# Second projection's bias: from a matmul of ones to an addition on GpSimd into the residual rows

## Chip, cores and metric

One core of one Trainium2 chip runs the kernel. The metric is the device time of one execution in microseconds (us), less is better. The engines are named as the profile names them: PE is TensorE (PEld its weight loads), DVE VectorE, ACT ScalarE, POOL GpSimd, SP SyncE, which here issues every DMA.

## What is computed

A small vision tower for 128 images of 12 channels, 224 x 224 pixels. Patches of 16 x 16 are summed per channel, and the 12 sums of a patch times a 12 x 192 matrix give a token: 196 tokens of width 192 for each image. Attention (12 heads of 16, causal, with ReLU in place of softmax) on the normalised tokens is added to them, which gives the residual rows h. Then comes the part that the change touches:

```python
patch_out = gelu(patch_tokens @ fc1_w.T + fc1_b) @ fc2_w.T + fc2_b
h = h + concatenate([cls_out, patch_out], axis=1)
```

Here patch_tokens are the normalised rows of h. The first 6 tokens of each image get cls_out instead, from a routed pair of experts without fc2_b. fc2_b has 192 numbers, the same for every token.

## The kernel before, in words

The 25088 tokens (128 x 196) are 49 blocks of 512, four tiles of 128 in each. A block goes through: patch sums, first normalisation, attention (by image, in 768 slots of one head pair each), second projection into h2_tok (the residual rows, a ring of three blocks), second normalisation into xhat, fc1 with GELU in six chunks of 128 hidden units, fc2 in four tiles.

The order of the work is written out by hand. Every engine walks over the same slot numbers s from -38 to the end and does in each what constants at the top (offsets from the block's first slot, lines 52 to 65) put there: a block begins every 15 or 16 slots. Each engine has one queue that is worked in order, and waits on semaphores for what it needs from others, so an engine may be several slots ahead of another.

What the change and the prediction touch:

- **fc2(b, i)**, lines 865 to 879, PE, at offsets 46, 48, 53, 56 of block b + 1 (FC2_SLOTS): the product of a tile's hidden rows with w2. Hidden rows and w2 are each held as f16 pairs of a high and a low part, so there are 6 x 3 = 18 matmuls of 192 columns. Ahead of them stands one with ones_pad (ones in rows 0 and 32) as weights and b2_stack (b2 x 64 as a high and a low part in rows 0 and 32) as moving operand, which opens the sum in PSUM with the bias. In the trace its name is f_ps<-b_stack,ones_pad. Most matmuls go through the helper in line 705.
- **residual(b, i)**, lines 1118 to 1124, DVE, one slot after fc2's second and fourth tile: o_tok = f_ps / 64 + h2_tok for two tiles. SP stores o_tok of a block (line 453) once both halves are there.
- **split_weights**, lines 1027 to 1044, DVE at slot -12: waits for the nine weight transfers that SP issues at slot -20 (load_weights, lines 423 to 430) and splits w1, w2 and b2. Behind it in DVE's queue are patch sums of the first blocks.
- **POOL's queue**, lines 540 to 555: in each slot it does in this order chunk m's hid_low (hid = gelu - hid, low part of a hidden chunk, line 537, six slots behind that chunk's fc1), u_split (line 495 and 497, u_tok: the patch sums as f16 pairs, offset -19), normal_p (lines 504 to 517, offset -15), normal_h (lines 524 to 531, offset 32) and halve (line 484: the two halves of half a tile of x are added, 6 of 8 half tiles, from offset -38 on in steps of two). DVE sums what POOL has halved three slots later, in patch_sums (line 1081). PE's transposes of u_tok (line 800) stand at offset -18.
- **class rows**, lines 455 to 462: at offset 34 SP waits for xhat and issues, for each piece of class rows in the block, one transfer of rows of xhat to cx and one of h2_tok to ch, 4 to 8 transfers in a block, all on semaphore cls_out. h2_tok must keep its value until they have read it.
- **x_ring**: six half tiles of x; SP loads a new one (line 409) when the sum of the one in its place is done.

Of the kernel before, what the change touches and what calls it, by code (L numbers as in the profile page):

```python
# [7 lines left out]
F32 = mybir.dt.float32  # L8
# [9 lines left out]
EMB = 192  # L18
# [6 lines left out]
TP = 128  # L25
# [33 lines left out]
V_SLOT, AV_SLOT = 5, 8  # L59
G_LEAD = 3  # L60
HEADS_SLOT, A_SLOT, WEIGHTS_SLOT = -20, -14, -12
FC1_BANK = (0, 1, 0, 0, 1, 0)
GATE_SLOTS = (792, 796, 802, 810, 813)
NORM_SLOT, EXP_SLOT = 803, 811
# [134 lines left out]
def vit_tower_kernel(nc, d, out):  # L199
    with ExitStack() as ctx:  # L200
        def sb(name, shape, dt):
            return ctx.enter_context(nc.sbuf_tensor(name, shape, dt))
# [22 lines left out]
        neg_lo = sb("neg_lo", [128, 1], F32)  # L225
        spread = sb("spread", [NCH, 64], F32)
        bias_row = sb("bias_row", [1, 64], F32)
        ones_pad = sb("ones_pad", [128, TP], F16)
        minus_half = sb("minus_half", [128, NT], F32)


# [11 lines left out]
        w2_hi = sb("w2_hi", [128, MT, EMB], F16)  # L243
        w2_lo = sb("w2_lo", [128, MT, EMB], F16)
        b1 = sb("b1", [128, MT], F32)
        b2_raw = sb("b2_raw", [64, EMB], F32)
        b2_stack = sb("b2_stack", [128, EMB], F16)
        b2_tmp = sb("b2_tmp", [64, EMB], F16)


        x_ring = sb("x_ring", [128, RING, HCH * PIX], F32)
# [120 lines left out]
        hid_set = sem("hid_set")  # L372
        fc2_full = sem("fc2_full")
        o_set = sem("o_set")
        out_done = [sem("out_done0"), sem("out_done1")]
        cls_out = sem("cls_out")
        cls_w_in = sem("cls_w_in")
# [14 lines left out]
        CH_BANKS = (g_ps, k1_ps)  # L392
        ATTN = 6
        CONSTS = 5
        WEIGHTS = 9
        HEADS_DONE, A_DONE = 20, 26

        block = ctx.enter_context(nc.Block())
# [2 lines left out]
        @block.sync  # L401
        def _(sp):
            def load_x(n):

                if n >= RING:
                    act = by_act(n - RING)
                    sp.wait_ge(x_summed if act else x_pooled, halves_before(n - RING + 1, act))
                src = d["x"][(n // 2) * TP:(n // 2 + 1) * TP, (n % 2) * HCH * PIX:(n % 2 + 1) * HCH * PIX]
                sp.dma_start(x_ring[:, n % RING, :], src).then_inc(x_in[n % RING], 16)

            for dst, src in ((c_raw[:, :], d["cw"]), (spread[:, :], d["spread"]), (bias_row[:, :], d["bias_row"]),
                             (b_attn, d["b_attn"]), (wa_raw[:, 0, :], d["wa_t"][0:128, :]),
                             (wa_raw[0:64, 1, :], d["wa_t"][128:EMB, :])):
                sp.dma_start(dst, src).then_inc(attn_in, 16)
            for n in range(2):
                load_x(n)
            for dst, src in ((ident16[:, :], d["ident16"]), (ident32[:, :], d["ident32"]), (head_sel[:, :], d["head_sel"]),
                             (mask_k0[:, :], d["mask_k0"]), (neg_lo[:, :], d["neg_lo"])):
                sp.dma_start(dst, src).then_inc(const_in, 16)
            for n in range(2, RING):  # L420
                load_x(n)

            def load_weights():

                for dst, src in ((w1_raw[:, 0, :], d["w1_t"][0:128, :]), (w1_raw[0:64, 1, :], d["w1_t"][0:64, :]),
                                 (w1_raw[64:128, 1, :], d["w1_t"][128:EMB, :]), (w1_raw[:, 2, :], d["w1_t"][64:EMB, :]),
                                 (w2_raw[:, :, :], d["w2_t"].rearrange("(m p) n -> p m n", p=128)),
                                 (b1[:, :], d["b1"]), (b2_raw[0:1, :], d["b2"]), (b2_raw[32:33, :], d["b2"]),
                                 (ones_pad[:, :], d["ones_pad"])):
                    sp.dma_start(dst, src).then_inc(wts_in, 16)  # L430

            def load_class_weights():

                sp.wait_ge(x_pooled, halves_before(NHALF, False))
                sp.wait_ge(x_summed, halves_before(NHALF, True))
                for dst, src in ((a_in[:, 0, :], d["a_in_t"][0:EH, :]), (a_in[:, 1, :], d["a_in_t"][EH:EMB, :]),
                                 (a_out_early[:, :, :], d["a_out_t"][0:HID // 2, :].rearrange("(m p) n -> p m n", p=128)),
                                 (a_out_late[:, :, :], d["a_out_t"][HID // 2:HID, :].rearrange("(m p) n -> p m n", p=128)),
                                 (b_in[:, :], d["b_in"]), (bal[:, :], d["bal"].partition_broadcast(128)),
                                 (b_out[:, :, :], d["b_out"].partition_broadcast(128).rearrange("p (a e) -> p a e", e=EMB))):  # L440
                    sp.dma_start(dst, src).then_inc(cls_w_in, 16)

            for s in range(FIRST_SLOT, LAST_SLOT):
                n = half_at(s, SUM)
                if n is not None and n + RING < NHALF:
                    load_x(n + RING)
                if s == HEADS_SLOT:
                    load_weights()
                blk = fc2_at(s, 2)
                if blk is not None and blk[1] == NT - 1:  # L450
                    b = blk[0]
                    sp.wait_ge(o_set, 2 * b + 2)
                    sp.dma_start(out[b * BT:(b + 1) * BT, :].rearrange("(k p) e -> p k e", p=TP),
                                 o_tok[:, b % 2, :].rearrange("p (k e) -> p k e", k=NT)).then_inc(out_done[b % 2], 16)
                b = block_at(s, XHAT_SLOTS[1] + 1)
                if b is not None:
                    sp.wait_ge(xhat_set, 2 * b + 2)
                    for img, tile, r, first, n in class_rows(b):
                        k = tile % NT
                        sp.dma_start(cx[img:img + 1, first:first + n, :], xhat[r:r + n, k, :]).then_inc(cls_out, 16)  # L460
                        sp.dma_start(ch[img:img + 1, first:first + n, :],
                                     h2_tok[r:r + n, b % H2_RING, k * EMB:(k + 1) * EMB]).then_inc(cls_out, 16)
                if s == GATE_SLOT:
                    sp.wait_ge(h2_full, 2 * NBLK)
                    sp.dma_start(gate_w, d["gate"].partition_broadcast(128).rearrange("p (n e) -> p n e", e=EMB)).then_inc(gate_in, 16)
                if s == first_slot(NBLK - 1) + SUM + 2 * HPB:
                    load_class_weights()

            for i in range(2):
                sp.wait_ge(out_done[i], 16 * ((NBLK + 1 - i) // 2))  # L470
            sp.wait_ge(cand_set, 2 * NCLS)
            sp.dma_start(out.rearrange("(b t) e -> b t e", t=TOK)[:, 0:NCLS, :], c_acc).then_inc(cls_done, 16)
            sp.wait_ge(cls_done, 16)
# [3 lines left out]
        def _(pool):  # L477
# [43 lines left out]
            def normal_h(b):  # L521
# [8 lines left out]
                pool.wait_ge(rstd2_set, b + 1)  # L530
                p.tensor_tensor(shift2[:, :], neg_mean2[:, :], rstd2[:, :], ALU.mult).then_inc(shift2_set, 1)

            def hid_low(n):

                b, m = divmod(n, MT)
                pool.wait_ge(gelu_set, n + 1)
                p.tensor_tensor(hid[:, b % 2, 1, m, :], gelu32[:, n % GELU_RING, :], hid[:, b % 2, 0, m, :],  # L537
                                ALU.subtract).then_inc(hid_set, 1)

            for s in range(FIRST_SLOT, LAST_SLOT):  # L540
# [6 lines left out]
                    normal_p(block_at(s, PN_SLOT))  # L547
                if block_at(s, STAT2_SLOT) is not None:
                    normal_h(block_at(s, STAT2_SLOT))
                n = half_at(s, HALVE)  # L550
                if n is not None and not by_act(n):
                    halve(n)
# [150 lines left out]
        def _(pe):  # L703
# [161 lines left out]
            def fc2(b, i):  # L865
# [5 lines left out]
                elif i % 2 == 0:  # L871
                    pe.wait_ge(o_set, 2 * b + i // 2)
                o = f_ps[1][:, (i % 2) * EMB:(i % 2 + 1) * EMB]
                mm(o, ones_pad[:, :], b2_stack[:, :], stop=False)
                for m in range(MT):
                    for part, w in ((0, w2_hi), (0, w2_lo), (1, w2_hi)):
                        ins = mm(o, hid[:, b % 2, part, m, i * TP:(i + 1) * TP], w[:, m, :], start=False,
                                 stop=m == MT - 1 and part == 1)
                ins.then_inc(fc2_full, 1)

# [80 lines left out]
        def _(dve):  # L961
# [65 lines left out]
            def split_weights():  # L1027
# [8 lines left out]
                step(v.tensor_scalar(w2_hi[:, :, :], w2_raw[:, :, :], WSCALE, None, ALU.mult))  # L1036
                step(v.scalar_tensor_tensor(w2_lo[:, :, :], w2_raw[:, :, :], WSCALE, w2_hi[:, :, :],
                                            ALU.mult, ALU.subtract))
                step(v.memset(b2_stack[:, :], 0.0))
                step(v.tensor_scalar(b2_stack[0:1, :], b2_raw[0:1, :], WSCALE, None, ALU.mult))  # L1040
                step(v.tensor_scalar(b2_tmp[32:33, :], b2_raw[32:33, :], WSCALE, None, ALU.mult))
                step(v.scalar_tensor_tensor(b2_stack[32:33, :], b2_raw[32:33, :], WSCALE, b2_tmp[32:33, :],
                                            ALU.mult, ALU.subtract))
                v.memset(st0[0:1, 0, 0:1], 0.0).then_inc(weights_split, 1)

            def split_g(u):
# [70 lines left out]

            def residual(b, i):
                dve.wait_ge(fc2_full, NT * b + 2 * i + 2)
                if i == 0:  # L1120
                    wait(dve, out_done[b % 2], 16 * (b // 2))
                c = slice(2 * i * EMB, (2 * i + 2) * EMB)
# [160 lines left out]
```

## Time and profile before

| | us |
|---|---|
| median of 3 runs | 1508.53 |
| lowest, highest | 1508.28, 1508.94 |
| the profiled execution, its own time | 1509.63 |
| span of that execution in the trace | 1507.8 |

| engine | busy us | share of the span | instructions |
|---|---|---|---|
| PE | 1378.3 | 91% | 17854 |
| DVE | 1278.2 | 85% | 2751 |
| ACT | 1150.5 | 76% | 3152 |
| POOL | 1089.9 | 72% | 1132 |

The mean granted clock of PE over the span is 0.99 of full. Busy times are unions of an engine's instructions; matmuls are pipelined, so that the mean of one (247 ns for 192 columns) is longer than the distance to the next. A row of a timeline or of the chain starts with its start and its duration in us; "[2.02 <-DVE pooled L1081]" behind a row says that the engine stood idle 2.02 us before it, until that line of that engine had finished. "x19" means that nineteen like instructions are merged.

### The profile page before, as it was taken

The numbers are of one execution on the slowest core, as the hardware profiler recorded it, in microseconds if no ns is written. First come the engines' busy times: TensorE is split into PE (matmuls) and PEld (weight loads), VectorE is DVE, ScalarE is ACT, GpSimd is POOL, SyncE is SP. The second block draws the span as 40 slices with busy tenths as digits, with TensorE's granted clock in tenths as the row PEclk, the third lists the DMA queues.
The fourth block names the chain that finished last, engine by engine and source line by source line (L and its number), as shares of the span: only waits on it lengthen the run. The fifth ranks groups of instructions, "written<-read, shape, count | busy, mean of one in ns | idle before, by whom it ended". The sixth has DMA issues, their size and how long they took to land.

```text
span 1507.8 us, 49039 instructions
## 1 busy us (share of the span) xinstructions
PE 1378.3 (91%) x17854; PEld 1050.5 (70%) x17854; DVE 1278.2 (85%) x2751; ACT 1150.5 (76%) x3152; POOL 1089.9 (72%) x1132
## 2 busy tenths in 40 slices
PE   7277999999999999999999999999999999999998
PEld 3145676777777777777777777777777777777687
DVE  3789998999989989989899999999998989987422
ACT  1247888878888888888888888888888888886531
POOL 4466978878878888787887977888878788753410
PEclk9989999999999999999999999999999999999999
DMA  8677776777777777777777777777777767751100
GB/s 314 224 285 253 246 258 218 254 251 245 250 246 256 262 238 242 257 259 259 230 252 249 249 248 241 254 264 234 247 252 257 264 227 253 252 173 35 54 22 16
DMA packets 89892, 342.70 MB, mean 227 GB/s; under 512 B 9897, under 2 KB 37559, under 8 KB 89336
## 3 DMA queue, kind: packets, MB, share of 16 engines
q1 hardware_dynamic: 89656, 339.56, 66.8%
q8 instruction: 147, 2.41, 0.6%
q14 instruction: 89, 0.73, 0.2%
HBM read 318.48 MB, written 19.86 MB: 224 GB/s over the span
## 4 chain that ended last, share of the span: by engine, by line
PE 51%; DVE 20%; ACT 13%; issue 13%; POOL 1%; DMA 1%; DVEq 0%; SPq 0%; ACTq 0%; POOLq 0%
PE f_ps L705 23%; PE y_ps L705 11%; PE s_ps L705 6%; DVE st L1055 5%; DVE g_stack L1049 4%; PE g_ps L705 4%; DVE pooled L1081 3%; PE k_ps L705 3%; ACT unused L587 3%; DVE st L1061 2%; ACT gelu L574 2%; ACT xhat L671 2%; PE m_ps L705 2%; ACT hid L575 2%; ACT p_stack L653 2%
## 5 line engine op out<-in xcount | busy, mean ns | idle before, releaser
L484 POOL TENSOR_TENSOR x_ring<-x_ring 128x768 f32<-128x768 f32 x294 | 535.0, 1825 | 26.6 <-DMA x_ring<-in_x 26.1
L1055 DVE SCALAR_TENSOR_TENSOR st<-s_ps,mask_k 128x392 f32<-128x392 f32 x768 | 425.1, 553 | 37.3 <-PE s_ps L705 36.4
L537 POOL TENSOR_TENSOR hid<-gelu,hid 128x512 f16<-128x512 f32 x294 | 339.5, 1162 | 43.7 <-ACT hid L575 43.6
L705 PE MATMUL f_ps<-w_hi,hid 128*128 128x192 f16 x2352 | 322.7, 246 | 0.7 <-issue 0.7
L705 PE MATMUL f_ps<-w_lo,hid 128*128 128x192 f16 x1176 | 289.2, 246 | 0.0
L1081 DVE TENSOR_REDUCE pooled<-x_ring 128x6 f32<-128x768 f32 x294 | 275.8, 940 | 8.4 <-POOL x_ring L484 8.3
L566 ACT ACTIVATE g_hi<-g_ps 128x392 f16<-128x392 f32 x384 | 190.2, 495 | 116.6 <-PE g_ps L705 115.1
L1049 DVE SCALAR_TENSOR_TENSOR g_stack<-g_hi,neg_lo,g_ps 128x392 f16<-128x392 f16 x384 | 234.7, 611 | 33.4 <-ACT g_hi L566 32.7
L705 PE MATMUL s_ps<-g_stack,p_stack 128*128 128x196 f16 x1536 | 253.9, 251 | 9.8 <-DVE st L1055 8.9
L587 ACT ACTIVATE unused<-x_ring 128x256 f16<-128x256 f32 x588 | 236.4, 410 | 3.7 <-DMA x_ring<-in_x 3.7
L705 PE MATMUL f_ps<-x_hi,w_hi 128*128 128x512 f16 x588 | 224.4, 382 | 5.8 <-ACT hid L575 3.3
L705 PE MATMUL f_ps<-x_hi,w_lo 128*128 128x512 f16 x588 | 223.6, 380 | 0.0
L574 ACT ACTIVATE gelu<-f_ps,b 128x512 f32<-128x512 f32 x294 | 202.1, 687 | 22.7 <-PE f_ps L705 21.5
L705 PEld LDWEIGHTS f_ps<-w_hi,hid 128*128 128x128 f16 x2352 | 215.1, 98 | 0.3
L705 PE MATMUL y_ps<-st,v 128*32 128x196 f32 (+1 forms) x6144 | 207.8, 284 | 0.0
L575 ACT ACTIVATE hid<-f_ps,b 128x512 f16<-128x512 f32 x294 | 202.7, 689 | 0.0
L705 PEld LDWEIGHTS y_ps<-st,v 128*32 128x32 f32 (+1 forms) x6144 | 154.6, 112 | 49.0 <-issue 15.1
L705 PE MATMUL g_ps<-p_stack,a_stack 128*128 128x196 f16 x768 | 130.8, 253 | 50.0 <-DVE g_stack L1049 49.1
L705 PEld LDWEIGHTS s_ps<-g_stack,p_stack 128*128 128x128 f16 x1536 | 134.5, 99 | 57.8 <-issue 19.7
L1061 DVE SCALAR_TENSOR_TENSOR st<-k_ps,mask_k 68x272 f32<-68x272 f32 x384 | 163.8, 427 | 1.6 <-PE k_ps L705 1.3
L705 PEld LDWEIGHTS g_ps<-p_stack,a_stack 128*128 128x128 f16 x768 | 60.4, 98 | 105.6 <-DVE g_stack L1049 79.0
L705 PE MATMUL k_ps<-g_stack,p_stack 128*68 128x68 f16 x1536 | 116.2, 199 | 0.1
(176 smaller groups left out, 2281.0 us busy)
## 6 DMA issues: line engine op xcount, KB each, us to landing
x_ring<-in_x SPq DMA_DIRECT2D x392, 768.0 KB, 5.8
out<-o_tok SPq DMA_DIRECT2D x49, 384.0 KB, 7.2
x_ring<-in_a_in_t SPq DMA_DIRECT2D x2, 1440.0 KB, 12.2
cx<-xhat SPq DMA_DIRECT2D x124, 4.5 KB
ch<-h_tok SPq DMA_DIRECT2D x124, 4.5 KB
a_out_early<-in_a_out_t SPq DMA_DIRECT2D x1, 1440.0 KB, 18.9
a_out_late<-in_a_out_t SPq DMA_DIRECT2D x1, 1440.0 KB, 20.5
y_t<-in_gate SPq DMA_DIRECT2D x1, 1152.0 KB, 5.7
```

What stands on the lines that cost most here:

```text
L484: p.tensor_tensor(w[:, :, 0:PIX // 2], w[:, :, 0:PIX // 2], w[:, :, PIX // 2:PIX], ALU.add).then_inc(x_halved, 1)
L537: p.tensor_tensor(hid[:, b % 2, 1, m, :], gelu32[:, n % GELU_RING, :], hid[:, b % 2, 0, m, :], ALU.subtract).then_inc(hid_set, 1)
L566: a.activation(g_hi[:, u % 2, :], g_ps[:, 0:2 * TOK], ACT.Copy).then_inc(g_hi_set, 1)
L574: a.activation(gelu32[:, n % GELU_RING, :], src, ACT.Gelu, bias=b1[:, m:m + 1], scale=1.0 / WSCALE)
L575: a.activation(hid[:, b % 2, 0, m, :], src, ACT.Gelu, bias=b1[:, m:m + 1], scale=1.0 / WSCALE).then_inc(gelu_set, 1)
L587: ins = a.activation(unused[:, c, :], x_ring[:, n % RING, c * PIX:(c + 1) * PIX], ACT.Copy, accum_out=pooled[:, b % 2, i // 2, k:k + 1])
L653: ins = a.activation(p_stack[r, j, dst:dst + n], m_ps16[r, src:src + n], ACT.Copy)
L705: return nc.tensor.matmul(o, lhs_t, rhs, start=start, stop=stop)
L1049: v.scalar_tensor_tensor(g_stack[:, u % 3, :], g_hi[:, u % 2, :], neg_lo[:, 0:1], g_ps[:, 0:2 * TOK], ALU.mult, ALU.add).then_inc(g_split, 1)
L1055: v.scalar_tensor_tensor(st0[:, s % S0_RING, :], s_ps[s % 2][:, 0:2 * TOK], 0.0, mask_k0[:, :], ALU.max, ALU.mult).then_inc(relu0_set, 1)
L1061: v.scalar_tensor_tensor(st1[:, q % S1_RING, :], k1_ps[0:K1, 0:4 * K1], 0.0, mask_k1[:, :], ALU.max, ALU.mult).then_inc(relu1_set, 1)
L1081: v.tensor_reduce(pooled[:, b % 2, i // 2, c:c + HCH], w[:, :, 0:PIX // 2], AX.X, ALU.add).then_inc(x_pooled, 1)
```

## The change

GpSimd adds b2, broadcast to 128 partitions and repeated for the four tiles, in place to h2_tok of each block at offset 42, after xhat has been made from it and after the class rows have been copied out. DVE's residual waits for that addition. The matmul of ones is gone from fc2, and so are ones_pad, b2_raw, b2_stack and b2_tmp with their transfers and DVE steps; SP brings b2_rows with one transfer.

```diff
+B2_SLOT = 42
-        ones_pad = sb("ones_pad", [128, TP], F16)
-        b2_raw = sb("b2_raw", [64, EMB], F32)
-        b2_stack = sb("b2_stack", [128, EMB], F16)
-        b2_tmp = sb("b2_tmp", [64, EMB], F16)
+        b2_rows = sb("b2_rows", [128, EMB], F32)
+        b2_added = sem("b2_added")
-        WEIGHTS = 9
+        WEIGHTS = 7
@@ load_weights (SP)
-                                 (b1[:, :], d["b1"]), (b2_raw[0:1, :], d["b2"]), (b2_raw[32:33, :], d["b2"]),
-                                 (ones_pad[:, :], d["ones_pad"])):
+                                 (b1[:, :], d["b1"]), (b2_rows[:, :], d["b2"].partition_broadcast(128))):
@@ POOL
+            def add_b2(b):
+
+                if b == 0:
+                    pool.wait_ge(wts_in, 16 * WEIGHTS)
+                pool.wait_ge(xhat_set, 2 * b + 2)
+                pool.wait_ge(cls_out, class_dmas(b + 1))
+                h = h2_tok[:, b % H2_RING, :].rearrange("p (k e) -> p k e", k=NT)
+                p.tensor_tensor(h, h, b2_rows[:, :].unsqueeze(1).broadcast_to([TP, NT, EMB]), ALU.add).then_inc(b2_added, 1)
+
@@ POOL's walk over the slots, between normal_h and halve
+                if block_at(s, B2_SLOT) is not None:
+                    add_b2(block_at(s, B2_SLOT))
@@ fc2 (PE)
-                mm(o, ones_pad[:, :], b2_stack[:, :], stop=False)
                 for m in range(MT):
                     for part, w in ((0, w2_hi), (0, w2_lo), (1, w2_hi)):
-                        ins = mm(o, hid[:, b % 2, part, m, i * TP:(i + 1) * TP], w[:, m, :], start=False,
+                        ins = mm(o, hid[:, b % 2, part, m, i * TP:(i + 1) * TP], w[:, m, :], start=m == 0 and part == 0 and w is w2_hi,
                                  stop=m == MT - 1 and part == 1)
@@ split_weights (DVE)
-                step(v.memset(b2_stack[:, :], 0.0))
-                step(v.tensor_scalar(b2_stack[0:1, :], b2_raw[0:1, :], WSCALE, None, ALU.mult))
-                step(v.tensor_scalar(b2_tmp[32:33, :], b2_raw[32:33, :], WSCALE, None, ALU.mult))
-                step(v.scalar_tensor_tensor(b2_stack[32:33, :], b2_raw[32:33, :], WSCALE, b2_tmp[32:33, :],
-                                            ALU.mult, ALU.subtract))
@@ residual (DVE)
                 dve.wait_ge(fc2_full, NT * b + 2 * i + 2)
+                dve.wait_ge(b2_added, b + 1)
```

On the host the array ones_pad is no longer made, and b2 is passed flat.

## Rows read from the trace of the kernel before

**Rows 1.** The page: busy time, share of the span and instructions of each engine.

```profile
PE 1378.3 (91%) x17854; PEld 1050.5 (70%) x17854; DVE 1278.2 (85%) x2751; ACT 1150.5 (76%) x3152; POOL 1089.9 (72%) x1132
```

**Rows 2.** Windows, 600 to 800: PE, PEld, DVE, ACT, POOL busy; clock, DMA share, GB/s.

```profile
600.00:800.00 200.00, 190.43 (x2631) 146.09 (x2620) 183.99 (x403) 167.86 (x462) 159.93 (x169) 1.00 0.76 252
```

**Rows 3.** Tile o_tok: the out stores, first and last start; landing of stores.

```profile
L453 SPq DMA_DIRECT2D out<-o_tok x49: 372/434/1432, 192.4 to 1455.0; - x49
...
DMA to landing us min/median/max: 2.5/7.2/9.0
```

**Rows 4.** The page: the chain that ended last, by engine and by line.

```profile
PE 51%; DVE 20%; ACT 13%; issue 13%; POOL 1%; DMA 1%; DVEq 0%; SPq 0%; ACTq 0%; POOLq 0%
PE f_ps L705 23%; PE y_ps L705 11%; PE s_ps L705 6%; DVE st L1055 5%; DVE g_stack L1049 4%; PE g_ps L705 4%; DVE pooled L1081 3%; PE k_ps L705 3%; ACT unused L587 3%; DVE st L1061 2%; ACT gelu L574 2%; ACT xhat L671 2%; PE m_ps L705 2%; ACT hid L575 2%; ACT p_stack L653 2%
```

**Rows 5.** Waits from 200 to 1400: us in total, times, longest.

```profile
POOL var L524 <- DVE mv L1105: 92.9, 44, 8.0
POOL u_tok L495 <- DVE pooled L1081: 69.6, 42, 5.0
PEld g_ps L705 <- DVE g_stack L1049: 59.9, 104, 1.6
...
DVE o_tok L1123 <- PE f_ps L705: 30.5, 33, 1.6
```

**Rows 6.** Groups of instructions: the matmuls of ones with the bias rows.

```profile
L705 PE MATMUL f_ps<-b_stack,ones_pad 128*128 128x192 f16 x196 | 48.5, 247 | 7.4 <-ACT hid L575 5.9 <-DVE o_tok L1123 0.8 <-POOL hid L537 0.4
```

**Rows 7.** The chain in order of time, four of its pieces.

```profile
62.09 1.52 DVE b_stack L1040
...
170.19 1.57 PE f_ps L705 x19
...
715.46 1.57 PE f_ps L705 x19
...
1451.13 3.29 PE f_ps L705 x38
```

**Rows 8.** Timeline of DVE in the set-up, from 53 to 69.

```profile
53.34 1.36 DVE L1030 TENSOR_SCALAR w_hi<-hid 128x2304 f16<-128x2304 f32 x1 [1.87 <-DMA ones_pad<-in_ones_pad]
...
61.92 0.14 DVE L1039 MEMSET b_stack<- 128x96 uint32 x1
...
64.32 0.06 DVE L1044 MEMSET st<- 1x1 f32 x1
64.41 4.39 DVE L1081 TENSOR_REDUCE pooled<-x_ring 128x6 f32<-128x768 f32 x5
```

**Rows 9.** Timeline of SP in the set-up: the last weight transfers issued.

```profile
46.91 0.60 SPq L430 DMA_DIRECT2D b_raw<-in_b  x2
47.56 0.35 SPq L430 DMA_DIRECT2D ones_pad<-in_ones_pad  x1
```

**Rows 10.** Groups of instructions on POOL: halving, p_tok, u_tok.

```profile
L484 POOL TENSOR_TENSOR x_ring<-x_ring 128x768 f32<-128x768 f32 x294 | 535.0, 1825 | 26.6 <-DMA x_ring<-in_x 26.1
...
L517 POOL TENSOR_TENSOR p_tok<-pn,p_tok 128x192 f16<-128x192 f32 x49 | 27.7, 565 | 4.0
...
L497 POOL TENSOR_TENSOR u_tok<-pooled,u_tok 128x96 f16<-128x96 f32 x49 | 18.3, 374 | 3.9
```

**Rows 11.** Timeline of POOL around the place of offset 42, one block.

```profile
241.56 1.15 POOL L537 TENSOR_TENSOR hid<-gelu,hid 128x512 f16<-128x512 f32 x1
242.68 1.82 POOL L484 TENSOR_TENSOR x_ring<-x_ring 128x768 f32<-128x768 f32 x1
246.52 0.26 POOL L495 CAST u_tok<-pooled 128x96 f16<-128x96 f32 x1 [2.02 <-DVE pooled L1081]
```

**Rows 12.** Timeline of POOL and PE: u_tok made, and its transposes.

```profile
708.25 0.37 POOL L497 TENSOR_TENSOR u_tok<-pooled,u_tok 128x96 f16<-128x96 f32 x1
...
711.09 0.41 PE L800 MATMUL m_ps<-ident,u_tok 128*64 128x128 f16 x4
```

**Rows 13.** Timeline of SP: the last class transfer of the block of rows 11.

```profile
237.63 0.67 SPq L461 DMA_DIRECT2D ch<-h_tok  x1
```

**Rows 14.** The page, DMA issues: KB each, median us to landing.

```profile
x_ring<-in_x SPq DMA_DIRECT2D x392, 768.0 KB, 5.8
```

More of the change, by code:

```diff
@@ L1256 @@
         bias_row[0, 16 * part + NCH] = 1
-    ones_pad = np.zeros((128, TP), np.float16)
-    ones_pad[0] = ones_pad[32] = 1
     arrays = {
@@ L1261 @@
         "mask_k0": np.concatenate([causal, causal], 1),
-        "neg_lo": -((rows // 32) % 2).astype(f)[:, None], "spread": spread, "bias_row": bias_row, "ones_pad": ones_pad,
+        "neg_lo": -((rows // 32) % 2).astype(f)[:, None], "spread": spread, "bias_row": bias_row,
         "x": lay(np.asarray(x).reshape(NIMG, NCH, SIDE, PATCH, SIDE, PATCH).transpose(0, 2, 4, 1, 3, 5)).reshape(
@@ L1268 @@
         "w1_t": lay(np.asarray(L0_ffn_fc1_w).T), "w2_t": lay(np.asarray(L0_ffn_fc2_w).T),
-        "b1": lay(np.asarray(L0_ffn_fc1_b).reshape(MT, 128).T), "b2": lay(np.asarray(L0_ffn_fc2_b).reshape(1, EMB)),
+        "b1": lay(np.asarray(L0_ffn_fc1_b).reshape(MT, 128).T), "b2": lay(np.asarray(L0_ffn_fc2_b).reshape(-1)),
         "gate": lay(np.asarray(L0_ffn_gate_pair).reshape(-1)),
```

## The prediction

> **What bounds the kernel now.** I read the page's busy shares first: PE 91% of the span, DVE 85%, ACT 76%, POOL 72% [rows 1]. No engine stands alone, so I went to one stretch of the steady state, 600 to 800 us [rows 2]: PE 190.4 of 200 us busy at a granted clock of 1.00 (2.4 GHz), DVE 184.0, ACT 167.9, POOL 159.9. The out stores go from 192.4 to 1455.0 us for blocks 0 to 48, so a block of 512 tokens takes (1455.0 - 192.4) / 48 = 26.30 us [rows 3]; it has 768 / 49 = 15.67 slots of 1.68 us. PE has about 1.25 us of gaps in a block, DVE some 2.1.
>
> The chain that ended last says who sets the pace: PE 51%, DVE 20%, ACT 13%, issue 13%, POOL 1% [rows 4]. So PE leads, but it hands over to DVE and ACT and comes back many times in a block. The waits between 200 and 1400 us show where: PE's weight loads for g wait 59.9 us for DVE's g_stack, and DVE waits 30.5 us in 33 places for the fc2 sums of PE (o_tok <- f_ps) [rows 5]. This is a ring of short hand-overs between two nearly full engines; a nanosecond taken from PE counts only where PE's run is on the chain. POOL on the contrary stands still 69.6 us at u_tok and 92.9 us at var, for DVE [rows 5]: it runs ahead of the others and waits for them.
>
> **What is removed on PE.** 196 matmuls (49 blocks x 4 tiles) of ones_pad with b2_stack. The group has 48.5 us busy and 247 ns each [rows 6], but that is pipelined time: a chain piece of 19 matmuls of this width takes 1.57 us [rows 7], so one costs 0.083 us. 196 x 0.083 = 16.2 us is the most that PE can give back. I then looked which of the 196 lie in a PE f_ps piece of the chain: 120 of them, the first in the piece at 170.19, the last two in that of 1451.13, where the class tail still hangs on PE [rows 7]. 120 x 0.083 = 9.9 us is what the present chain would lose. The chain as it was stays a chain, so a saving beyond that needs it to be drawn wrongly; a smaller saving comes where another chain was nearly as long. The waits at the hand-overs are mostly longer than 0.083 us (DVE's for f_ps 0.9 us on the mean, PE's weight loads' for g_stack 59.9 / 104 = 0.6) [rows 5], so few are close calls. I take three quarters, **7.4 us**, between 0 and 16.2.
>
> **What goes in the set-up.** On DVE four steps for b2_stack: between 61.92 and 64.41, less a memset of 0.06 us that stays: 2.4 us [rows 8]. They are in front of five waiting patch sums, each of which frees a slot of x_ring for a load, and block 0's u_tok waits for these sums; the chain goes through b_stack at 62.09 [rows 7]. I take **2.4 us**. On SP nine weight transfers become seven: the two b2 rows and ones_pad, issued from 46.91 to 47.91 [rows 9], become one of 96 KB. DVE stands still 1.87 us for the last of them before it splits w1 [rows 8]. The semaphore can fire earlier by the 0.65 us between the two last issues, or not at all, as 64 KB more have to come in; the x loads behind are issued earlier by as much. I take **0.3 us**, between 0 and 0.65.
>
> **What is added on POOL.** 49 tensor_tensor of 128x768 f32. The shape stands in the trace: the halving, two f32 inputs, 1825 ns. The input that is repeated over k is the one thing it has not; the p_tok subtraction has such an input and takes 565 ns for 192 elements, the u_tok one 374 ns for 96 [rows 10], so 191 ns for 96 more, 1.71 us for 768. Between 1.71 and 1.83 I take 1.83: 89.4 us of POOL, 1.83 us in each block. POOL's load goes from 21.0 us a block (159.9 / 200 x 26.30) to 22.9 of about 26.1. This is the one point where a rule speaks against the change. The Trainium skill, GPSIMD Engine Reference, section Elementwise, gives 2.6 cycles an element for two inputs, at 1.2 GHz an estimated 1.66 us, and its Perfetto Trace Analysis, section Optimizing GPSIMD Operations, advises to prefer other engines where possible. Counted so, the trade is a bad one, some 80 us on POOL for 16 on PE; the rows bear out the price, and what decides is whether POOL's queue has room where the add is put.
>
> Where it is put: POOL meets it at offset 42 of a block, one before or in the same slot as chunk 5 of the block before (offset 58 there, 42.33 here). Example: hid at 241.56, halving at 242.68, then 2.02 us of idling until u_tok at 246.52 [rows 11]. So the add goes in front of an idle time that it fills: over the 42 blocks between 200 and 1340 us this idling is 0.58 to 4.98, 1.66 on the mean (69.6 us / 42). Behind u_tok PE's transposes start 2.1 to 4.7 us, on the mean 3.5, after u_tok is ready, as from 708.62 to 711.09 [rows 12]. What else is queued behind the add is due later: chunk 5's hid_low 3.67 slots ahead of fc2 by the program (6.2 us), the halving 3 slots (5.0 us) ahead of its sum, each beside POOL's own lead. So 1.83 us is covered by 1.66 + 3.5. Cover gone, each microsecond would cost one: 49 blocks x 1.83 = 90 us at the very most.
>
> **The waits that come with it.** The add waits for xhat (offset 33, nine slots earlier; over long before) and for cls_out, the landing of cx and ch of its own block. Behind the wait on POOL stand hid_low, the halving and u_tok; for them wait fc2, DVE's sums and PE's transposes. SP issues the last ch at 237.63 and POOL comes to the add at 241.56 [rows 11, 13]: 3.9 us. Over the 42 blocks this is 3.9 to 7.1 us, mean 5.3. How long these 4.5 KB transfers take to land the trace does not show. Its nearest rows: out stores 2.5 to 9.0 us, median 7.2, x loads of 768 KB 5.8 [rows 3, 14]. They are far smaller but stand in the same queue, so I take 5 us: no wait in half the blocks, up to 1.1 in the tightest. It begins to cost when landing is over 5.3 + 1.66 + 3.5 - 1.83 = 8.6 us on the mean. So 0 is my value; the costs are under the slower rival. By the Trainium skill, DMA: Bandwidth & Descriptors, section Anatomy of one DMA, a small transfer has some 2 us of fixed time, in which case POOL would never wait here. DVE's residual waits for b2_added too; it comes 22 slots (37 us) behind the add, so it finds it done, and I put the 98 waits at nothing.
>
> **Sum.** 7.4 + 2.4 + 0.3 = 10.1 us. The profiled execution took 1509.63 us (span 1507.8), 1.1 above the median of the runs, so its 1499.5 is 1508.53 - 10.1 = **1498.4 us** for the median.
>
> **Rivals.** (a) *Another engine takes over*: DVE, with 184.0 of 200 us against PE's 190.4 [rows 2], is so near that the ring keeps its length; then PE's gaps grow instead. For it: DVE's and ACT's 33% of the chain. Against: DVE's own 30.5 us of waits for f_ps. Then a quarter of 9.9 and the set-up remain: 1508.5 - 2.5 - 2.7 = 1503.3. (b) *All of it counts*: 16.2 + 3.05 = 19.3, 1489.3. Needs the chain of the page to be misdrawn at the 76 others. (c) *POOL becomes late*, slower than before: its place is u_tok, behind the add's wait for cls_out. It decides from a landing of 8.6 us on the mean. At 9.0, the longest of the out stores, u_tok is 0.4 us late in each block: 49 x 0.4 = 19.6, less 10.1, gives 1518. (d) *The change does not do what it says for the time*: PE's sequence is shorter, but each shortened group only waits longer for the next thing from DVE or ACT. Then the set-up alone is left, or not even that: 1506 to 1508.5. Against it stand the 120 places on the chain.
>
> **Chances.** Forecast 0.56 (1494 to 1501.5), (a) 0.19 (1501.5 to 1505.5), (b) 0.05, (c) 0.10, (d) 0.10. Some 0.2% (3.0 us) is what a measurement of this kernel can tell from no change: faster than 1505.5 is the first three, 0.56 + 0.19 + 0.05 and little of (d), 0.80; same 0.10; slower 0.10. The range 1492.0 to 1507.0 takes in forecast, (a) and half of (d); left out are (c), (b) and the rest of (d), about 2 in 10.
>
> **What would show it.** PE f_ps <- b_stack gone, PE's busy time lower by some 16 us, chain pieces of 18 in place of 19. A POOL group h_tok x49 near 1.8 us, its idle time before (behind cls_out) near nothing, the idling at u_tok from 1.66 us a block to near 0.3, that at var about as before. DVE's first sum after the weights at about 61.7 in place of 64.4. The out stores 26.1 to 26.2 us apart. It is wrong if PE m_ps L800 waits for POOL u_tok in the steady state, if the POOL add idles for DMA by over 2 us, or if PE's busy share in 600 to 800 us falls while the store distance stays 26.3.

## The result, and the profile after

The changed kernel takes 1504.36 us (median, 1501.22 to 1509.75), the kernel before beside it 1508.51; ratio 0.9975, 95% interval 0.9966 to 0.9983. By the medians that is 4.2 us faster where 10.1 were forecast: the sign is right, the time lies inside the range, the size is less than half. The profiled execution took 1503.36 us.

The page: PE's busy time is 15.0 us less, POOL's 85.4 more [rows 1].

```profile
PE 1363.3 (91%) x17658; PEld 1033.9 (69%) x17658; DVE 1276.6 (85%) x2747; ACT 1149.5 (77%) x3152; POOL 1175.3 (78%) x1181
```

Windows, 600 to 800, columns as in [rows 2], and tile o_tok, the stores [rows 3]: (1448.8 - 192.3) / 48 = 26.18 us a block, against 26.30. The forecast had said 26.1 to 26.2.

```profile
600.00:800.00 200.00, 189.20 (x2597) 145.58 (x2595) 183.64 (x403) 169.72 (x470) 173.67 (x180) 1.00 0.76 253
```

```profile
L451 SPq DMA_DIRECT2D out<-o_tok x49: 373/433/1881, 192.3 to 1448.8; - x49
...
DMA to landing us min/median/max: 2.5/7.2/9.1
```

The chain by engine: PE 44% where it was 51%, DVE 24% where it was 20% [rows 4].

```profile
PE 44%; DVE 24%; issue 14%; ACT 13%; POOL 2%; DMA 1%; DVEq 0%; SPq 0%; ACTq 0%; POOLq 0%
```

The waits from 200 to 1400 [rows 5]: POOL's idling at u_tok has gone from 69.6 to 9.8 us and that at var from 92.9 to 74.5. That is where most of the 85.4 us of additions went. The last line is the whole wait for the class transfers in this stretch.

```profile
POOL var L522 <- DVE mv L1108: 74.5, 43, 6.0
PEld g_ps L714 <- DVE g_stack L1052: 64.2, 109, 1.6
...
DVE o_tok L1127 <- PE f_ps L714: 32.0, 33, 3.1
...
POOL u_tok L493 <- DVE pooled L1084: 9.8, 6, 3.0
...
POOL h_tok L538 <- DMA ch<-h_tok: 0.3, 1, 0.3
```

The group of the additions, and POOL's timeline at the block of [rows 11]. The addition is in front of the hid, and u_tok follows without an idle time, 0.69 us earlier than it did before.

```profile
L538 POOL TENSOR_TENSOR h_tok<-h_tok,b_rows 128x768 f32<-128x768 f32 x49 | 90.9, 1855 | 1.6 <-DMA ch<-h_tok 1.6
```

```profile
241.16 1.83 POOL L538 TENSOR_TENSOR h_tok<-h_tok,b_rows 128x768 f32<-128x768 f32 x1
242.94 1.17 POOL L544 TENSOR_TENSOR hid<-gelu,hid 128x512 f16<-128x512 f32 x1
244.06 1.85 POOL L482 TENSOR_TENSOR x_ring<-x_ring 128x768 f32<-128x768 f32 x1
245.83 0.29 POOL L493 CAST u_tok<-pooled 128x96 f16<-128x96 f32 x1
```

**Where the time came from and went.** The store at 1332.81 us before starts at 1326.52 after, a lead of 6.3 us, of which 5.2 came between the stores at 275 and 1333. Then a thing appears that no row of before had at this length: PE stands still for 2.73 us in the middle of an fc2 tile, behind its second matmul, with its operands there and nothing to release it. PE's timeline and the chain of the changed kernel:

```profile
1337.03 0.25 PE L714 MATMUL f_ps<-w_hi,hid 128*128 128x192 f16 x1
1337.11 0.25 PE L714 MATMUL f_ps<-w_lo,hid 128*128 128x192 f16 x1
1340.09 0.33 PE L714 MATMUL f_ps<-w_hi,hid 128*128 128x192 f16 x2 [2.73 <-issue]
```

```profile
1337.36 2.73 issue
1340.09 1.90 PE f_ps L714 x16
1341.99 0.33 PE g_ps L714 x2
1342.31 0.33 PE s_ps L714 x2
1342.64 2.02 PE f_ps L714 x5
1344.66 0.17 PE s_ps L714 x2
...
1344.96 1.08 PE f_ps L714 x5
```

Behind it the granted clock is low for a while: five fc1 matmuls take 2.02 us where they take 1.08 at 2.4 GHz. (The granted clock from 1341 to 1345 us is 0.57, against 1.00 in before.) By the store at 1404 the lead is 2.7 us; 3.6 us have gone. This is the largest single loss, and the experiments turn on it. At the store of 1455 the lead is 6.3 us again; this last gain goes with the granted clock, as is shown further down.

### The profile page after: what moved, and what is told of

Same layout as the page of the kernel before. It is cut to its first block, busy times and chain, and to the rows that moved or that the text cites. A ratio compares the mean times of both kernels' runs of the same rounds, so it can differ in the third digit from the quotient of the medians.

```text
span 1501.6 us, 48790 instructions
## 1 busy us (share of the span) xinstructions
PE 1363.3 (91%) x17658; PEld 1033.9 (69%) x17658; DVE 1276.6 (85%) x2747; ACT 1149.5 (77%) x3152; POOL 1175.3 (78%) x1181
## 3 DMA queue, kind: packets, MB, share of 16 engines
q8 instruction: 146, 2.39, 0.6%
## 4 chain that ended last, share of the span: by engine, by line
PE 44%; DVE 24%; issue 14%; ACT 13%; POOL 2%; DMA 1%; DVEq 0%; SPq 0%; ACTq 0%; POOLq 0%
PE f_ps L714 19%; PE y_ps L714 10%; DVE st L1058 6%; PE s_ps L714 6%; DVE g_stack L1052 5%; PE g_ps L714 4%; DVE pooled L1084 4%; DVE st L1064 3%; PE k_ps L714 3%; ACT unused L596 2%; ACT gelu L583 2%; ACT hid L584 2%; ACT xhat L680 2%; DVE y_t L1074 2%; ACT p_stack L662 2%
## 5 line engine op out<-in xcount | busy, mean ns | idle before, releaser
L714 PE MATMUL g_ps<-p_stack,a_stack 128*128 128x196 f16 x768 | 131.1, 253 | 53.3 <-DVE g_stack L1052 52.0
```

Of the source, the lines that this page charges most:

```text
L714: return nc.tensor.matmul(o, lhs_t, rhs, start=start, stop=stop)
```

## The experiments

A "lead" is the start of a store in the kernel before less the start of the same store in the run, both from their profiles, so it compares one execution with one. A "stop" is an idle time of PE that nothing releases ("issue" in the waits). Times in the text are medians; each has its ratio to the kernel before on the same chip, and since the runs were made on several chips, differences between runs go by the ratios.

**1. The parts apart.** Four kernels. For e1 and e3 a matmul of the old size is put back:

```diff
+                mm(o, ident16[:, :], w2_lo[:, 0, :], stop=False)
                 for m in range(MT):
```

and for e1 and e2 the addition and the wait for it are taken out:

```diff
-                if block_at(s, B2_SLOT) is not None:
-                    add_b2(block_at(s, B2_SLOT))
...
-                dve.wait_ge(b2_added, b + 1)
```

> The set-up of the changed kernel alone: seven weight transfers, no DVE steps for b2. The matmul at the head of fc2 stays in number and size but multiplies the identity by a slice of w2's low part, and nothing is added on GpSimd, so b2 is left out and a wrong product stands in its place. By my prediction's term for the set-up 2.7 us less than before (about 1505.8). By what the changed kernel's trace shows (weights land 0.55 us later, one w1_lo split takes 2.44 us in place of 0.96 beside POOL's halving, and the rest of the lead is gone at 120 us): within 0.5 us of before.

> The changed kernel without the 49 additions on GpSimd and without DVE's wait for them; b2 is left out of the result. If GpSimd's additions are hidden (my theory): the same as the changed kernel, within 1 us (1503.4 to 1505.4), and u_tok again waits some 70 us for DVE. If the additions or their wait for the class transfers eat the missing gain (rival): 1498 to 1501.

> The changed kernel with a matmul of the old size put back at the head of each fc2 tile (identity by a slice of w2's low part, so a wrong product is added to the sum). Additions hidden: as e1, within 1 us, near 1508. Additions not hidden: 2 to 6 us above e1. With e1 and e2 it gives the worth of the 196 matmuls with and without the additions; by the trace of the changed kernel 6 to 7 us.

> The changed kernel itself, for a second profile and times beside the other three: 1504.4, and if PE's stall of 2.73 us without a cause at 1337 us belongs to the program it stands there again; if it is chance it stands elsewhere or is absent, and then the profiled run is 3 to 4 us shorter.

| run | matmul | addition | us | ratio, 95% interval | less than before |
|---|---|---|---|---|---|
| e1 | yes | no | 1507.17 | 0.9985, 0.9976 to 0.9993 | 2.3 |
| e3 | yes | yes | 1507.60 | 0.9989, 0.9979 to 0.9998 | 1.7 |
| e2 | no | no | 1505.21 | 0.9964, 0.9948 to 0.998 | 5.4 |
| e4 | no | yes | 1503.11 | 0.9966, 0.9953 to 0.9979 | 5.1 |

(The last column is one less the ratio, times 1508.82.) The additions cost 0.6 us with the matmul and 0.3 without it, far less than the intervals: hidden, though a cost of 1 to 2 us is not excluded. In e2 POOL idles 64.4 us at u_tok again. The set-up is worth 2.3 us (1.1 to 3.6), so my reading of the changed kernel's trace, that nothing of it was left, was wrong, and the prediction's 2.7 stood. Taking the matmuls out is worth 3.2 us (e2 against e1) and 3.5 us (e4 against e3) in all, each known to some 2 to 3 us, not the 7.4 of the forecast nor the 6 to 7 I expected here.

In the traces of all three (the changed kernel, e2, e4) PE stands still at the same place of the program: 2.73 us in e2, 3.28 in e4. PE's timelines of e2 and e4:

```profile
1340.46 0.47 PE L712 MATMUL f_ps<-w_hi,hid 128*128 128x192 f16 x2 [2.73 <-issue]
```

```profile
1343.48 0.33 PE L714 MATMUL f_ps<-w_hi,hid 128*128 128x192 f16 x2 [3.28 <-issue]
```

In front of it are 16293 matmuls in each. Shorter ones, of 0.5 to 1.7 us, stand behind 1904, 8192, 8917, 12787 and 15205 matmuls, not all of them in each run. In e1 and e3, with the matmul, the longest after 200 us is 0.3 us.

**2. The instruction stream.** The page of the changed kernel lists a queue "q8 instruction" with 146 packets and 2.39 MB, 16 KB each:

```profile
q8 instruction: 146, 2.39, 0.6%
```

One of these is in the microsecond from 1337 to 1338, the one before in that from 1322. The DMA view of 1337.2 to 1337.3 has it:

```profile
q8 instruction: 1, 0.02, 79.6%
```

Taken at 64 bytes an instruction, a packet is 256 instructions. I infer from their number that they are PE's, and the counts of the pages fit: 147 packets in before, 146 in the changed kernel with 392 instructions less, 147 again in e6 with 256 more. Each removed matmul took its weight load with it, so the stream is 392 instructions shorter, and 352 at block 44. Two kernels move the ends of the packets against the work, with matmuls at a place where PE idles and into a bank that nobody reads (48 in e5, 128 in e6):

```diff
+                if s == -13:
+                    for _ in range(48):
+                        mm(f_ps[0][:, 0:8], ident16[:, :], ident16[:, 0:8])
```

Two more spread the class weight transfers, as they stand in the queue at 1330 us:

```diff
+                if b % 8 == 2 and b // 8 < len(pieces):
+                    sp.dma_start(*pieces[b // 8]).then_inc(cls_w_in, 16)
```

> The changed kernel with 48 matmuls of 8 columns (96 instructions with their weight loads) put into PE's stream at slot -13, where PE idles for the first p_stack; they write a PSUM bank that nobody reads. Theory: PE's 2.73 us stall at 1340 us is a late packet of its own instructions (16 KB, 256 instructions of 64 bytes if the queue's 146 packets and 2.39 MB are taken so); where a packet ends shifts by 96 against the work, which is where it stood in the kernel before at block 44 (352 instructions fewer, modulo 256). Then the stall at 1340 is gone and the stretch from the store at 1333 to that at 1404 us loses nothing of the lead. Rival (the stall comes from the work itself, a wait that the profile hides): it stays, 2.5 to 3.5 us.

> The same with 128 such matmuls, 256 instructions, one whole packet: the ends of packets stand at the same work as in the changed kernel. Theory: the stall near 1340 us is back in the same group of matmuls, 2.5 to 3.5 us. If only the time at which PE comes there matters and not the count, it looks like the run with 96.

> The changed kernel with five of the seven class weight transfers (those that have buffers of their own: a_out_early, a_out_late, b_in, bal, b_out) issued one by one at blocks 2, 10, 18, 26 and 34 instead of together at 1330 us. Theory: PE's instruction packet no longer stands behind 5 MB of transfers, the stall of 2.7 to 3.3 us at 1340 is gone or under 1 us, and the time is 2 to 3.5 us below the changed kernel's, 1500 to 1502. Rival (stall has nothing to do with those transfers): no difference to the changed kernel, within 1 us.

> The kernel before with the class weights spread in the same way. It has no stall at that place, so by the theory within 1 us of before. If the early transfers do something else that helps or harms both kernels (rival), it moves as much as the changed kernel does when spread.

e5: 1500.45 us in two executions (0.9946, 0.9928 to 0.9963), the stall gone. e6: 1505.02 (0.9976, 0.9964 to 0.9988), the stall back, 2.14 us where 2.5 to 3.5 were expected, behind 16421 matmuls: exactly the old place with the 128 added ones. PE's timeline of e6:

```profile
1340.36 0.33 PE L714 MATMUL f_ps<-w_hi,hid 128*128 128x192 f16 x2 [2.14 <-issue]
```

The rival that the work itself holds a hidden wait falls with e5; that idle-time matmuls help by themselves falls with e6. e7: 1502.78 (0.996, 0.9948 to 0.9972), e8: 1509.49 (1.0004, 0.9996 to 1.0013). In e7 the stall is still there, 2.14 us at 1337.67, though five of the seven transfers have left; 2.9 us of its lead stand at the first store already, long ahead of the stall. So the theory that the packet stands behind those five transfers is not borne out. What is left at that time, the two of 1440 KB for a_in, I did not move.

That the stops are late packets can be read off all the traces together. The 17 profiles (before, the changed kernel and e1 to e15) have 39 stops of over 0.15 us behind 150 us, from 0.16 to 3.28 us long. Every one of them ends 2.17 to 2.89 us after the start of a q8 packet, while such packets start some 10 us apart. At 1340 us in the changed kernel the packet starts at 1337.25 and PE runs again at 1340.09, 2.84 us later; in e4 it starts at 1340.82, when PE has stood for 0.6 us, and PE runs again at 1343.48. So PE stops when a packet starts less than those 2.2 to 2.9 us of work ahead of its need. What makes a packet start late is not shown.

**3. Both ways round.** If the ends of packets decide, the kernel before can be made slower by the same means.

> The changed kernel with 176 idle-time matmuls at slot -13 in PE's stream, 352 instructions, which is 96 modulo 256. Theory (the ends of PE's instruction packets against the work decide): as with 96, no stall without a releaser over 1 us after 200 us, and 1499.5 to 1502. Rival (the count does not matter, 96 was luck): as with 256, near 1505, with 2 to 3 us of stall at 1340.

> The kernel before with 80 such matmuls, 160 instructions: at block 44 its packets then end where those of the changed kernel do (352 fewer instructions there, 160 + 96 = 256). Theory: it now stalls for 1 to 3 us near 1340, and takes 1509 to 1512. Rival: nothing, 1508 to 1509.

> The kernel before with 48 such matmuls, to see whether the added matmuls help by themselves (by keeping PE's clock up in the set-up, say). Theory: they do not, 1508 to 1510, since the kernel before has no stall to lose. Rival: 1504 to 1506, as the changed kernel gained some 4 us by them.

> The changed kernel with 48 idle-time matmuls, and b2_rows brought by a transfer of its own at slot 0 with a semaphore of its own, so that DVE's split of the weights waits for six transfers. Theory: the six land by 53.3 us or before, the w1_lo split takes 0.96 us instead of 2.44 beside GpSimd's halving, the first patch sum after the weights starts at 62 us or before (63.9 in the changed kernel), and the time is 0.5 to 2.5 us below the run with 96, 1498 to 1500.

e10: 1515.57 us, 1.0044 (1.0032 to 1.0057): 6.6 us slower than before, more than the 1509 to 1512 us of the theory. It has a stall of 2.02 us at 1262 and one of 2.71 at 1349, which before has not. The waits of e10 from 150 to 1400 where nothing released PE, then its timeline:

```profile
PE f_ps L705 <- issue: 3.6, 2, 2.7
...
PE k_ps L705 <- issue: 2.0, 1, 2.0
```

```profile
1349.00 0.24 PE L705 MATMUL f_ps<-w_lo,hid 128*128 128x192 f16 x1 [2.71 <-issue]
```

e11: 1511.01, 1.0013 (1.0004 to 1.0023), 2.0 us slower, with stops of 1.0 and 0.5 us of its own: added matmuls do not help by themselves. e9: 1502.05, 0.9948 (0.9936 to 0.9961), 4.2 us under e6 by the ratios with more instructions than e6, though a stall of 1.91 us appears at 284, so "none over 1 us" was missed. e12: 1500.95, 0.9946 (0.9932 to 0.9959), as e5: the six transfers did not land earlier (54.20 us against 53.3 expected) and the split still took 2.44 us, so the idea of taking b2 out of DVE's wait brought nothing, and the 1498 to 1500 us were missed. In all seven kernels with matmuls added in the set-up DVE has the weights at 54.2 to 54.4 us, in the ten others at 53.3 to 53.9, so the added matmuls are not quite free there.

**4. The matmul's time alone.** A matmul of 8 columns at the head of the tile keeps PE's instructions in number and place as they were before:

```diff
+                mm(o[:, 0:8], ident16[:, :], w2_hi[:, 0, 0:8])
                 for m in range(MT):
```

> The changed kernel with a matmul of 8 columns at the head of each fc2 tile, whose result the next matmul overwrites: as many instructions on PE, in the same places, as in the kernel before, so that its packets end where they did, but next to none of the removed matmul's time. Theory (removed matmul time worth 5 to 7 us, lost in part by the ends of packets): no stall without a releaser over 1 us after 200 us, the lead at the store of 1333 us 4 to 6 us, the time 1500 to 1503, below the changed kernel though PE does more. Rival (the 196 matmuls are worth only the 3 to 4 us that the first four runs show): 1504 or more.

> The same without the additions on GpSimd and the wait for them, b2 left out: with PE's stream alike in both, what the additions cost alone. Theory: hidden, within 1 us of the run with the additions. Rival: 1 to 3 us less.

> The run with 48 idle-time matmuls once more, with more rounds, beside these two: 1500 to 1502, under the changed kernel by 3 us, and again no stall over 1 us after 200 us.

| run | us | ratio, 95% interval | lead at 275 | at 1333 | at 1404 | at 1455 |
|---|---|---|---|---|---|---|
| changed kernel | 1504.36 | 0.9975, 0.9966 to 0.9983 | 1.1 | 6.3 | 2.7 | 6.3 |
| e4, the same | 1503.11 | 0.9966, 0.9953 to 0.9979 | 1.1 | 3.5 | 0.9 | 2.9 |
| e6, whole packet | 1505.02 | 0.9976, 0.9964 to 0.9988 | 1.4 | 5.4 | 4.1 | 6.0 |
| e13, 8 columns | 1501.45 | 0.9948, 0.9936 to 0.9960 | 3.4 | 7.3 | 7.9 | 9.6 |
| e14, the same, no addition | 1501.60 | 0.9953, 0.9939 to 0.9967 | 1.2 | 4.6 | 5.3 | 7.0 |
| e15, 48 matmuls | 1498.57 | 0.9937, 0.9925 to 0.9949 | 2.3 | 7.5 | 7.8 | 10.2 |

e13 executes one matmul more in each tile than the changed kernel and is faster: by the ratios 4.1 us against the first measurement of the changed kernel, 2.7 against e4, whose interval overlaps its own. Its only difference is those 196 matmuls. Its lead of 3.4 us at 275 is above the others', so a part of its gain was there ahead of the stops; at 1333 it leads by 7.3 where 4 to 6 were expected. The group, and all that PE waited without a releaser from 200 to 1400:

```profile
L714 PE MATMUL f_ps<-w_hi,ident 128*128 128x8 f16 x196 | 33.4, 171 | 7.9 <-ACT hid L584 6.4 <-DVE o_tok L1128 0.8 <-POOL hid L544 0.4
```

```profile
PE s_ps L714 <- issue: 0.4, 1, 0.4
```

The rows that answer to this in the changed kernel, same view and stretch:

```profile
PE f_ps L714 <- issue: 3.1, 2, 2.7
...
PE k_ps L714 <- issue: 1.3, 2, 1.1
```

e14 against e13 shows the additions hidden once more (ratios 0.9953 and 0.9948). e15 is the version that beats both: 9.5 us under before, and below the 1500 to 1502 expected.

**5. Gain and stops added up.** The stretch between the stores at 275 and 1333 us, 39 blocks, in every profile:

| kernels | gain of lead | stops of PE in it | sum |
|---|---|---|---|
| matmul of 192 columns: e1, e3, e8, e10, e11 | -0.5, 0.1, -0.1, -2.3, -1.3 | 0.3, 0, 0, 2.0, 1.6 | -0.3 to 0.4 |
| matmul of 8 columns: e13, e14 | 3.9, 3.4 | 0.4, 0.4 | 4.2, 3.8 |
| no matmul: changed, e2, e4 | 5.2, 4.7, 2.4 | 0.5, 2.1, 3.6 | 5.7, 6.8, 6.0 |
| no matmul, moved: e5, e6, e7, e9, e12, e15 | 5.3, 4.0, 4.3, 2.7, 5.1, 5.2 | 0.3, 1.5, 1.2, 2.5, 0.5, 1.5 | 5.2 to 6.7 |

A microsecond of stop costs about a microsecond, and with the stops added back the nine kernels without the matmul agree: 5.2 to 6.8 us, 5.8 on the mean.

## Why the prediction was right or wrong

**The failed step is that the first term, 7.4 us, was taken as the whole of what 196 matmuls do to PE.** The forecast treated PE's stream as time on the array and put nothing for its fetching. Being 392 instructions shorter moved the ends of the stream's packets to places where they stop PE: 4.4 us of stops between 200 and 1400 in the changed kernel's profile and 7.7 in e4's, against 0.7 in before. With that disturbance the matmuls were worth 3.2 to 3.5 us. Where the count of instructions was moved: e13 against e3, both with the additions, is (0.9989 - 0.9948) x 1508.8 = 6.2 us and e14 against e1, both without, 4.8, each with 8 columns still there; e15 against e3 is 7.8, e5 and e12 6.5. Each of these is known to some 2 to 3 us.

**Its size as a chain term was good.** 7.4 us for 49 blocks are 0.15 a block. With the stops added back the kernels without the matmul gain 5.8 us in 39 blocks, which is 0.15 as well. That three quarters of the 120 places was so near is luck in part, as no row had given that share. The chain's bound of 9.9 us, 0.20 a block, was not passed, and rival (b), all 16.2 us, is out. Rival (a), DVE taking over, has the nearest time, 1503.3, but its reason for it, a quarter of 9.9 us left of the matmuls, is not what the stretch shows. PE's share of the chain did fall, to 42 to 45% in all nine kernels without the matmul, from 51 or 52% in those with it; that this keeps the gain under the bound fits, but no run shows it.

**The set-up**: 2.7 forecast, 2.3 measured (e1, 1.1 to 3.6 by its interval; e3, which shares it, 1.7). But the landing went the wrong way, and the first sum after the weights came at 63.91 us, not at the 61.7 of the forecast. The seventh transfer landed later, not earlier, and the split that follows fell beside a halving on POOL. DVE's timeline of the changed kernel, then of e1, where the weights came 0.39 us earlier:

```profile
53.89 1.36 DVE L1038 TENSOR_SCALAR w_hi<-hid 128x2304 f16<-128x2304 f32 x1 [2.42 <-DMA b_rows<-in_b]
...
56.27 2.44 DVE L1041 SCALAR_TENSOR_TENSOR w_lo<-hid,w_hi 64x768 f16<-64x768 f32 x1
...
63.91 0.95 DVE L1084 TENSOR_REDUCE pooled<-x_ring 128x6 f32<-128x768 f32 x1
```

```profile
53.50 1.36 DVE L1037 TENSOR_SCALAR w_hi<-hid 128x2304 f16<-128x2304 f32 x1 [2.03 <-DMA b_rows<-in_b]
...
55.88 0.96 DVE L1040 SCALAR_TENSOR_TENSOR w_lo<-hid,w_hi 64x768 f16<-64x768 f32 x1
...
62.03 0.95 DVE L1083 TENSOR_REDUCE pooled<-x_ring 128x6 f32<-128x768 f32 x1
```

The same instruction takes 0.96 or 2.44 us, so 0.39 us of landing becomes 1.88 at the first patch sum. The Trainium skill, SBUF — State Buffer, section Who interferes with whom, says that a DVE instruction with two SBUF inputs contends with a GpSimd instruction that reads SBUF; this one has two, and POOL starts a halving at 56.07. The trace agrees. Which of the two starts first decides: in three of the 17 profiles (before, e1, e7) DVE's instruction starts ahead of the halving, by 0.02 to 0.22 us, and takes 0.96 us; in the other 14, e8 with the old set-up among them, the halving has started, and it takes 2.44 to 2.55. So the short time in before's profile was chance and no property of that kernel.

The 2.4 us for the four b2 steps have the same flaw. In before the second of them took 1.52 us [rows 7]; in e8, e10 and e11, with the same steps, it took 0.25, and all four 1.1 us. DVE's timeline of e8:

```profile
63.73 0.25 DVE L1048 TENSOR_SCALAR b_stack<-b_raw 1x192 f16<-1x192 f32 x1
```

**The additions**: 1.83 us forecast, 1855 ns on the mean; hidden within the intervals, as forecast, in e3 against e1, e4 against e2 and e14 against e13. The idling at u_tok fell to 0.23 us a block (9.8 / 42; 0.3 forecast), and that at var from 92.9 to 74.5, where "about as before" was said. The wait for cls_out was 0.3 us in the stretch: rival (c) did not come up. Where an addition did wait, the wait gives the landing after SP's last issue: 1.95 us in block 0 and 5.96 at 487 us in the changed kernel, so 5 us is a value between. All its waits together are 1.6 us, where the prediction, from the Trainium skill's 2 us of fixed time, said that POOL would never wait; the section it names describes transfers issued by GpSimd, and SP issues these. Beside the class weights it is longer: one addition of e15, at 1353.6 us, waits 5.3 us, and its lead does not fall for it.

```profile
POOL h_tok L538 <- DMA ch<-h_tok: 5.3, 1, 5.3
```

The rule against the trade, that GpSimd is slow at elementwise work, was near on the price (1.66 us estimated, 1.855 measured) and did not bear on the time. Rival (d) is out as it was described: the saving was not eaten by waits for DVE or ACT, and the kernels with few stops (e5, e9, e12, e13, e15) are 7.8 to 9.5 us under before.

**The end of the program.** From the store at 1404 to that at 1455 the lead of the changed kernel grows by 3.6 us, which is no gain of the change. It goes with PE's granted clock from 1400 to 1450. Where that is 1.00 (changed, e5, e9, e11) the lead grows by 2.8 to 3.6 us, where it is 0.97 (ten runs) by 1.2 to 2.5, and where it is 0.90 (e3, e12) it falls by 1.3 and 0.5; before itself has 0.93. Windows, 1400 to 1450, columns as in [rows 2], of before, the changed kernel and e3:

```profile
1400.00:1450.00 50.00, 44.42 (x354) 33.60 (x352) 22.76 (x37) 27.88 (x49) 21.00 (x19) 0.93 0.15 49
```

```profile
1400.00:1450.00 50.00, 43.28 (x360) 33.15 (x359) 23.38 (x38) 26.10 (x47) 24.23 (x20) 1.00 0.16 51
```

```profile
1400.00:1450.00 50.00, 44.44 (x338) 33.78 (x336) 22.27 (x36) 26.45 (x47) 25.69 (x20) 0.90 0.15 49
```

**What stays open.** That the count of instructions ahead of the work decides where PE stops is shown by e5, e6, e10 and e13, and that a stop waits for a 16 KB packet by the 39 stops. Why a packet starts late at one place and not at another is not settled: in e15 a packet too comes 16 us behind the one before it (1323 and 1339), and PE stops for only 0.47 us there.

```profile
1342.35 0.66 PE L714 MATMUL y_ps<-st,v 128*32 128x196 f32 x16 [0.47 <-issue]
```

Of e10's loss, the 5.2 us by which it is behind at 1404 are about its stops (0.9, 2.0 and 2.7); its other executions are up to 3.8 us longer than the profiled one, and no trace shows those. What sets the granted clock at the end is open too.

## What to carry to other kernels

Count an instruction removed from a long unrolled stream twice: as time on the chain, and as a shift of everything behind it in the instruction fetch. After such a change look in the waits for PE idling that only "issue" ends, and if it is there, put matmuls into idle time of PE and measure again before judging the change. Work that is slow on an engine with room (POOL was 72% busy) was hidden here because it was put in front of a wait that this engine has anyway, and the idle time ahead of that wait, block by block, is the number to read. And a duration taken from one profile can hold a wait for another engine: compare it in a second profile before it becomes a term.

## What the runs showed of the hardware

- PE can stop for up to 3.3 us without a releaser in a straight stream. All 39 stops over 0.15 us in 17 profiles end 2.17 to 2.89 us after an instruction packet started. The Trainium skill, Runtime: NRT & Kernel Launch, section Instruction fetch mechanics, says that streams are refilled in 16 KiB blocks of 256 instructions and that crossing one is mostly hidden. The packets' size agrees with the page's queue (2.39 MB in 146). "Mostly hidden" holds for before (0.67 us in all); in the changed kernel 4.4 us were not hidden between 200 and 1400. The stop at 1340 was followed by half clock there (five matmuls 2.02 us, not 1.08), as in e2 and e7; in e4, e6 and e10 stops of 3.28, 2.14 and 2.71 us were not.
- The same kernel with 160 more instructions at an idle place was 0.44% slower (e10), the changed one with 96 more 0.3 to 0.4% faster (e15 against the two ratios of the changed kernel): as much as the whole change brought.
- A DVE instruction with two SBUF inputs took 2.44 to 2.55 us in place of 0.96 when a POOL instruction of 1.8 us had started before it (14 profiles), and 0.96 when it started first, by as little as 0.02 us (3 profiles).
